# Query and key projections of the first 256 tokens ahead of the value projections, in a transformer block on eight cores

### What is the reference?

```python
x = x + attention(layernorm_channels(x))   # 8 heads of 64, 1024 tokens
#   q, k, v = xs @ W.T + b ; softmax(q k / 8) v ; @ Wo.T + bo
t = tokens(x)
t = t + ffn(layernorm_tokens(t))           # two small nets, one-hot adds
```

### Which lines change?

The head weights of heads 0 and 1 are loaded ahead of the value weights. Their high parts are made by ScalarE and their low parts by VectorE (x0, x1), where GpSimd made both before (W0 v0 W1 v1). The projections of the two heads are cut into six pieces instead of four: for each head tokens 0 to 255, 256 to 511 and 512 to 1023. The two pieces of tokens 0 to 255 (Q0, Q1) stand ahead of the second pair of token transposes and of the first values, and go to the banks of the values; the value tiles 0 and 1 then wait for these banks. Head 1's last piece (Q5) stands behind the first scores. The passes of a piece wait one by one for the parts that they read.

```diff
 FRONT = {
-    "tensor": """Z9 T0 T1 Z12 T2 T3 B0 B1 a0 a1 T4 T5 B2 B3 b0 b1 T6 T7 V2 B4 B5 V3 B6 B7 Q0 V4 Q1 Q2 V5 Q3 P0 P1 V6
-        A0 t0 V7 A1 t1 A2 t2""",
-    "scalar": """M0 N0 w2 w3 B0 B1 M1 N1 B2 B3 M2 V0 V1 N2 M3 V2 B4 B5 N3 V3 B6 B7 w5 Q0 V4 Q1 Q2 V5 Q3 P0 V6
-        A0 t0 A1 V7 t1 A2 t2""",
-    "vector": """D0 w4 T0 T1 N0 T2 T3 w0 w1 B0 B1 N1 s0 s1 T4 T5 N2 V0 B2 B3 V1 T6 T7 N3 V2 B4 B5 V3 B6 B7 Q0 V4 w5 Q1 Q2
-        V5 P0 Q3 r0 P1 V6 A0 t0 r2 V7 A1 t1 A2 t2""",
-    "gpsimd": """g1 w2 w3 g3 W0 v0 W1 v1 W2 v2 W3 v3 A0 A1 A2""",
+    "tensor": """Z9 T0 T1 Z12 B0 B1 Q0 Q1 T2 T3 a0 a1 T4 T5 b0 b1 B2 B3 V2 T6 T7 V3 B4 B5 Q2 B6 B7 V4 Q3 Q4 V5 P0 P1
+        Q5 V6 A0 t0 V7 A1 t1 A2 t2""",
+    "scalar": """x0 M0 N0 B0 B1 x1 w2 w3 Q0 Q1 M1 N1 V0 V1 B2 B3 M2 N2 V2 M3 N3 V3 B4 B5 Q2 B6 B7 w5 V4 Q3 Q4 V5 P0
+        Q5 V6 A0 t0 A1 V7 t1 A2 t2""",
+    "vector": """D0 w4 T0 T1 N0 x0 B0 B1 x1 w0 w1 Q0 Q1 T2 T3 N1 s0 s1 T4 T5 V0 V1 B2 B3 N2 V2 T6 T7 N3 V3 B4 B5 Q2
+        B6 B7 w5 V4 Q3 Q4 V5 P0 P1 Q5 r0 V6 A0 t0 r2 V7 A1 t1 A2 t2""",
+    "gpsimd": """g1 w2 w3 g3 W2 v2 W3 v3 A0 A1 A2""",
 }
+PIECES = [(0, 0, 256), (1, 0, 256), (0, 256, 512), (0, 512, 1024), (1, 256, 512), (1, 512, 1024)]
+LAST_PIECE = (4, 6)
...
     def duplicate_keys(h):
-        sp.wait_ge(S["f_qk_lo"], NCH * (h + 1))
+        sp.wait_ge(S["f_qk_lo"], LAST_PIECE[h])
...
+    head_weights(0)
+    head_weights(1)
     sp.dma_start(M["raw_wv"][:, 2:4, :], dram["wv"][:, 2:4, :]).then_inc(S["wv_in0"], 16)
     image(1)
     sp.dma_start(M["raw_wv"][:, 0:2, :], dram["wv"][:, 0:2, :]).then_inc(S["wv_in1"], 16)
-    head_weights(0)
     image(2)
-    head_weights(1)
     image(3)
...
-    return (B["pq0"], B["pq1"], B["pv1"], B["pq1"])[n]
+    h, first, last = PIECES[n]
+    return B[("pv0", "pv1", "pq0", "pq1", "pv1", "pq1")[n]][:, 0:last - first]
...
         elif kind in "Vab":
...
+            if n < 2 and first == 0:
+                pe.wait_ge(S["f_qk_lo"], n + 1)
...
         elif kind == "Q":
-            h, chunk = divmod(n, NCH)
-            if n < 2:
-                pe.wait_ge(S["f_lo"], HALF * (n + 1))
-                pe.wait_ge(S["f_norm"], 7 + n)
-            elif n == 2:
+            h, first, last = PIECES[n]
+            bank, tokens = qk_bank(B, n), slice(first, last)
+            if n == 2:
+                pe.wait_ge(S["f_norm"], 7)
+            elif n == 3:
+                pe.wait_ge(S["f_norm"], 8)
+            elif n == 4:
                 pe.wait_ge(S["f_vlo"], 4)
-            else:
-                pe.wait_ge(S["f_qk_lo"], 2)
+            elif n == 5:
+                pe.wait_ge(S["f_qk_lo"], 4)
+            pe.wait_ge(S["w_hi"], h + 1)
+            pe.wait_ge(S["f_hi"], last // P)
+            qk_passes(bank, WQ[h], tokens, 0, CT)
             pe.wait_ge(S["w_lo"], h + 1)
-            qk_passes(qk_bank(B, n), WQ[h], chunk, 0, 12).then_inc(S["f_qk"], 1)
+            qk_passes(bank, WQ[h], tokens, CT, 2 * CT)
+            pe.wait_ge(S["f_lo"], last // P)
+            qk_passes(bank, WQ[h], tokens, 2 * CT, 3 * CT).then_inc(S["f_qk"], 1)
...
+        elif kind == "x":
+            act.wait_ge(S["wqk1_in" if n else "wqk_in"], 16)
+            (q, raw_q), (k, raw_k) = head_halves(M["WQ"], M[f"raw_q{n}"], n)
+            act.activation(q[:, 0], raw_q, ACT.Copy, scale=QSCALE)
+            act.activation(k[:, 0], raw_k, ACT.Copy).then_inc(S["w_hi"], 1)
...
+        elif kind == "x":
+            dve.wait_ge(S["w_hi"], n + 1)
+            (q, raw_q), (k, raw_k) = head_halves(M["WQ"], M[f"raw_q{n}"], n)
+            dve.scalar_tensor_tensor(out=q[:, 1], in0=raw_q, scalar=QSCALE, in1=f32(q[:, 0]), op0=ALU.mult, op1=ALU.subtract)
+            dve.tensor_tensor(k[:, 1], raw_k, f32(k[:, 0]), ALU.subtract).then_inc(S["w_lo"], 1)
```

More of the change, by code:

```diff
@@ L436, in gpsimd_program @@
         elif kind == "W":
-            raw = M["raw_q1" if g == 1 else "raw_q0"]
-            if g == 1:
-                pool.wait_ge(S["wqk1_in"], 16)
-            else:
[L442 to L446, removed]
+            raw = M["raw_q0"]
+            pool.wait_ge(S["wqk_in"], 16 * g)
+            pool.tensor_scalar(halves(raw, 0), halves(raw, 0), QSCALE, 1.0, ALU.mult, ALU.mult).then_inc(S["w_scale"], 1)
+            if g < 4:
+                pool.wait_ge(S["f_qk"], LAST_PIECE[g - 2])
+            else:
                 pool.wait_ge(S["a_proj"], NCH * (g - 3))
-            pool.wait_ge(S["w_scale"], g + 1)
+            pool.wait_ge(S["w_scale"], g - 1)
             pool.tensor_copy(WQ[g % 2][:, 0, :, :], raw[:, :, :]).then_inc(S["w_hi"], 1)
         elif kind == "v":
-            raw = M["raw_q1" if g == 1 else "raw_q0"]
+            raw = M["raw_q0"]
             pool.wait_ge(S["w_hi"], g + 1)
@@ L520, in qk_bank, with head_halves @@
 def qk_bank(B, n):
-    return (B["pq0"], B["pq1"], B["pv1"], B["pq1"])[n]
+    h, first, last = PIECES[n]
+    return B[("pv0", "pv1", "pq0", "pq1", "pv1", "pq1")[n]][:, 0:last - first]
+def head_halves(WQ, raw, h):
+    return [(WQ[h][:, :, :, k * D:(k + 1) * D], halves(raw, k)) for k in range(2)]
 def row_bank(B, u):
@@ L553, in tensor_program, with qk_passes @@
     pJ, pO, py, pl = (B[n] for n in ("pJ", "pO", "py", "pl"))
-    def qk_passes(bank, W, chunk, first, last):
+    def qk_passes(bank, W, tokens, first, last):
         passes = [(w, xx, k) for w, xx in ((0, XH), (1, XH), (0, XL)) for k in range(CT)]
@@ L558, in qk_passes @@
             w, xx, k = passes[n]
-            mm = pe.matmul(bank[:, :], W[:, w, k, :], xx[:, k, chunk * 512:(chunk + 1) * 512],
-                           start=(n == 0), stop=(n == len(passes) - 1))
+            mm = pe.matmul(bank, W[:, w, k, :], xx[:, k, tokens], start=(n == 0), stop=(n == len(passes) - 1))
         return mm
@@ L614, in project @@
                 pe.wait_ge(S["a_proj_out"], NCH * (h - 2) + chunk)
-        mm = qk_passes(pJ, WQ[h % 2], chunk, first, last)
+        mm = qk_passes(pJ[:, :], WQ[h % 2], slice(chunk * 512, (chunk + 1) * 512), first, last)
         if last == 12:
@@ L760, in tensor_program @@
             first, last = {"V": (0, 12), "a": (0, 8), "b": (8, 12)}[kind]
-            if n == 7:
-                pe.wait_ge(S["f_qk_lo"], 3)
+            if n < 2 and first == 0:
+                pe.wait_ge(S["f_qk_lo"], n + 1)
+            elif n == 7:
+                pe.wait_ge(S["f_qk_lo"], 5)
             elif n >= 5:
@@ L962, in scalar_program @@
         elif kind == "Q":
-            h, chunk = divmod(n, NCH)
-            cs = slice(chunk * 512, (chunk + 1) * 512)
+            h, first, last = PIECES[n]
+            cs = slice(first, last)
             bank = qk_bank(B, n)
```

### What does the profiler show before the change?

One profiled execution on the slowest core, in us unless ns is written; L12 is line 12 of the kernel. 1 busy time (PEld: TensorE's weight loads), 2 busy tenths in 40 slices (PEclk: granted clock), 3 DMA queues, 4 the chain that ended last, 5 costly groups with the idle time before them and its releaser, 6 DMA issues.

```text
span 334.1 us, 4914 instructions; the slowest of 8 cores (331.1 to 334.1 us)
## 1 busy us (share of the span) xinstructions
PE 319.3 (96%) x1695; PEld 258.8 (77%) x1695; DVE 256.3 (77%) x508; ACT 221.2 (66%) x407; POOL 132.8 (40%) x129
## 2 busy tenths in 40 slices
PE   6899999999999999999999999989999999999993
PEld 5687888787878788888888888868788877757582
DVE  1688658978787778878878788898979798879552
ACT  1466436868677786876878768896666575456632
POOL 0323116243743552654554534574654343331200
PEclk9899999999999999999999999999999999999998
DMA  6920043003303224411410434358000000000006
GB/s 158 325 88 31 0 96 95 0 2 94 94 33 94 44 62 119 96 31 35 113 42 1 96 94 126 96 125 224 1 0 2 0 2 0 0 3 0 32 31 190
DMA packets 12313, 22.37 MB, mean 67 GB/s; under 512 B 1280, under 2 KB 3456, under 8 KB 12160
## 3 DMA queue, kind: packets, MB, share of 16 engines
q1 hardware_dynamic: 12288, 22.05, 25.1%
HBM read 9.46 MB, written 2.10 MB: 35 GB/s over the span
## 4 chain that ended last, share of the span: by engine, by line
PE 80%; DVE 10%; ACT 5%; DMA 2%; issue 2%; SPq 0%; ACTq 0%
PE pT L587 14%; PE pJ L559 9%; PE pO L603 8%; PE pO L604 8%; PE pS L577 8%; PE pS L576 8%; PE pJ L637 6%; PE pv L779 4%; PE pq L559 2%; DVE PL L1084 2%; DMA consts<-in_consts 2%; PE pv L730 1%; DVE OT L1068 1%; DVE OT L1067 1%; ACT OB L880 1%
## 5 line engine op out<-in xcount | busy, mean ns | idle before, releaser
L457 POOL TENSOR_SCALAR PR<-PR,rinv 128x1024 f32<-128x1024 f32 x64 | 72.0, 1125 | 113.5 <-DVE rinv L1058 113.5
L1084 DVE TENSOR_TENSOR PL<-pT,PH 128x512 fp32r<-128x512 f32 x128 | 82.2, 684 | 24.0 <-ACT PH L902 23.3
L902 ACT ACTIVATE PH<-pT 128x512 fp32r<-128x512 f32 x128 | 69.6, 596 | 42.2 <-PE pT L587 41.9
L1054 DVE TENSOR_REDUCE nmax<-pS 128x1 f32<-128x1024 f32 x64 | 78.0, 1218 | 11.8 <-PE pS L577 11.4
L871 ACT ACTIVATE PR<-pS,nmax 128x1024 f32<-128x1024 f32 x64 | 71.5, 1118 | 1.6 <-DVE nmax L1054 1.2
L587 PE MATMUL pT<-consts,PR 128*128 128x128 f32 x512 | 67.3, 274 | 2.7 <-DVE PL L1084 2.4
L587 PEld LDWEIGHTS pT<-consts,PR 128*128 128x128 f32 x512 | 58.8, 141 | 13.7 <-issue 4.8
L576 PE MATMUL pS<-KHL,QS 128*128 128x512 f32 x128 | 50.5, 395 | 0.2 <-ACT PR L871 0.2
L577 PE MATMUL pS<-KHL,QS 128*128 128x512 f32 x128 | 50.3, 393 | 0.0
L603 PE MATMUL pO<-PH,VS 128*128 128x512 f32 x120 | 48.7, 406 | 0.5 <-DVE OT L1068 0.5
L604 PE MATMUL pO<-PL,VS 128*128 128x512 f32 x120 | 47.3, 394 | 0.0
(11 more groups left out here) (208 smaller groups left out, 450.1 us busy)
## 6 DMA issues: line engine op xcount, KB each, us to landing
KHL<-HL SPq DMA_DIRECT2D x22, 256.0 KB, 3.6
QS<-HL SPq DMA_DIRECT2D x22, 128.0 KB, 3.0
X<-in_x_tokens SPq DMA_DIRECT2D x4, 512.0 KB, 9.6
raw_q<-in_wqk SPq DMA_DIRECT2D x8, 256.0 KB, 3.6
raw_wv<-in_wv SPq DMA_DIRECT2D x2, 512.0 KB, 8.2
KHL<-KHL SPq DMA_DIRECT2D x2, 512.0 KB, 4.3
raw_image<-in_wo SPq DMA_DIRECT2D x1, 1024.0 KB, 6.5
X<-in_x SPq DMA_DIRECT2D x2, 512.0 KB, 7.6
```

Source lines behind the costliest of these rows:

```text
L457: pool.tensor_scalar(PR[g % 2][:, :], PR[g % 2][:, :], M["rinv"][:, g:g + 1], 1.0, ALU.mult, ALU.mult)\
L902: act.activation(PH[ck % 2][:, 4 * half:4 * half + 4, (g % 4) * P:(g % 4 + 1) * P], pT[half][:, :].rearrange("p (k n) -> p k n", k=4), ACT ...
L1054: dve.tensor_reduce(nmax[:, g:g + 1], pS[g % 2][:, :], AX.X, ALU.max, negate=True).then_inc(S["a_max"], 1)
L1084: dve.tensor_tensor(PL[ck % 2][:, ks, qs], pT[half][:, :].rearrange("p (k n) -> p k n", k=4), f32(PH[ck % 2][:, ks, qs]), ALU.subtract).th ...
```

### How fast was the old version?

| | us |
|---|---|
| median of 3 runs | 339.06 (338.1 to 339.21) |
| the profiled execution's own time | 335.88 |
| its span, slowest core | 334.1 |
| spans of all cores | 331.1 to 334.1 |
| TensorE busy | 319.3 (96% of the span) |
| VectorE busy | 256.3 (77%) |
| ScalarE busy | 221.2 (66%) |
| GpSimd busy | 132.8 (40%) |

### What happened to the run time?

Run time went up by 2.5%.

The changed kernel takes 347.18 us (median) against 338.58 us beside it: the ratio is 1.0251, with a 95% interval of 1.0222 to 1.0281, or 8.5 us slower. Forecast were 344.3 us, in a range of 341.0 to 347.3. Some executions, 12 us and more longer, had a lower granted clock on cores of one die; the ratios here are of the other executions alone, while the medians are of all.

What follows compares the result with a forecast made beforehand. The prediction took TensorE to bound the rearranged stretch and the attention behind it. Its terms, +0.4 narrower pieces, +3.0 key copy, +2.5 front idle, -0.7 softmax lead, made about +5.2 us: 344.3 us, range 341.0 to 347.3.

Steps and rivals of the forecast that it cites:

- A wait of 3.0 us for the key copy: Before the first scores: TensorE waits about 3.0 us for head 0's keys, with only 4.25 us of work left in between.
- the old cover: Three projections of about 2.7 us each, said to stand between head 0's last projection and the first scores before the change.
- the sum: The forecast's total of its terms: +0.4 +3.0 +2.5 -0.7, about +5.2 us.
- The front loses 2.5 us of idle time: Ahead of the scores: VectorE's later statistics, normalisations and transposes idle TensorE 2.5 us, after what early projections fill.
- 0.4 us for the narrower pieces: In the projections: two of four 512-token projections become two 256-token ones each, estimated at 0.4 us more.
- 3.5 us were forecast for their statistics and what follows: In the front: VectorE's statistics of tokens 256 to 511, and the later normalisations and transposes, come some 3.5 us later.
- The reason given: In the front: VectorE takes over the low parts from GpSimd and evicts two projections before the statistics, some 3.5 us later.
- 0.7 us come back from a longer lead of the softmax: In the attention: softmax has a longer lead over the transposes, giving back up to 1 us, -0.7 in the total.
- The way to a faster time: Gapless front wins 1.5 us, key copy lands 2 us sooner, lead gives 1 us: 338.0 us; faster had chance 0.06.

### Why was the prediction right on the sign and short by 3 us?

The main cause of the 8.5 us, the largest that an experiment sets apart, is that the first scores lost their cover: from the end of head 0's last projection it takes 7.3 us until its keys are evicted and copied and the first score starts, and head 1's last projection no longer stands in that time. TensorE waited 3.1 us for the copy on every core. With that projection alone put back in front of the scores the changed kernel's ratio to the kernel before fell from 1.0251 to 1.0146, 3.6 us less, and with it alone put behind the scores the kernel before became 3.4 us slower (342.01 us, ratio 1.0100). These times hold everything that the order brings: the wait, the slower clock behind it, and a late reciprocal (below). The other 5 us lie in the front, where several causes act together. The measured 347.18 us lie just inside the end of the range, 347.3 us: two terms were too small or missing, and one had the wrong sign.

- **A wait of 3.0 us for the key copy: right.** It was the old time from projection to landing (7.3 us) less the work that now stands in it (4.25 us). Measured were 3.1 us, and the 7.3 us did not move. (One of the three projections named as the old cover is a value tile; its time is the same, and the sum does not change.)
- **A size that the sum left out: the clock behind the wait.** After the 3.1 us of idle time the granted clock over the scores was 0.57 in the slowest core (1.00 before), and the first eight score multiplications took 3.2 us to the start of the next work instead of 1.8. By the medians of the cores their starts lay within 2.8 us instead of 1.7; on one core they did not change. The sum had the wait and nothing for the work behind it.
- **The front loses 2.5 us of idle time and 0.4 us for the narrower pieces: right in kind, too small.** The first score moved from 47.6 to 53.4 us by the medians of the cores, although 2.8 us of projection had left the stretch ahead of it: 8.6 us of TensorE's time, 3.1 of them the copy and some 5.5 the front, against 2.9 forecast. This is the mis-sized term. Of it the 0.4 us fits: twelve multiplications of 256 columns took 1.5 us and twelve of 512 took 2.77, about 0.1 us more for each of the four narrow pieces. The idle time does not: TensorE's waits ahead of the first score, without loads, warm-up and the key copy, grew from 1.5 to 6.5 us by the medians. The normalisation of tokens 256 to 511 came 5.2 us later; 3.5 us were forecast for their statistics and what follows.
- **What made the front's part larger.** The reason given was VectorE's extra work: the low parts of the head weights, and two evictions ahead of the statistics. The four evictions of these two projections took 2.0 us in the slowest core. What the low parts cost is not shown: with the split given back to GpSimd nothing was won (ratio 1.0122 against 1.0094), but GpSimd's subtractions then ran beside VectorE's first normalisation, which came 1.6 us later. What the prediction left out is VectorE's two copies of value weights, which its new list puts ahead of the statistics of tokens 256 to 511. They ended 2.6 us later by the medians (17.3 against 14.7 us): they started 1.7 us later, and the pair grew by 0.9 us (by core from 1.0 to 2.6 us to 2.0 to 3.0 us). On five cores VectorE waited 0.2 to 0.9 us for their load, now behind 512 KB of head weights (before, two cores waited 1.0 to 1.1 us); on the other three the copies ran beside GpSimd's subtractions from the start and took 1.5 us each, against 0.38 us alone. With the load moved up and the subtractions held back, on top of the projection put back, 1.8 us of time went by the ratios (1.0146 to 1.0094, intervals that overlap a little). The Trainium skill, "SBUF — State Buffer", section "Who interferes with whom", says that VectorE's copies and casts can take a pair of SBUF ports which GpSimd shares, and that the engine that issues first holds the pair for its whole instruction while the other blocks. The trace agrees: 1.5 us beside GpSimd's two subtractions, 0.38 us without them.
- **0.7 us come back from a longer lead of the softmax: wrong.** Instead 0.74 us were lost on every core. In VectorE's new list the reciprocal of the first row sums stands behind the eviction of head 1's last projection. With that projection back in front of the scores this wait was gone. The changed kernel's timeline (slowest core) has the reciprocal at 64.51 us, though ScalarE had the sums at 59.26, and TensorE waited 0.74 us for the rows that GpSimd scales with it:

```profile
59.07 0.19 ACT L886 ACTIVATION_READ_ACCUMULATOR PR<-pS,nmax 128x1 f32 x1
...
63.72 0.76 DVE L1308 SCALAR_TENSOR_TENSOR KHL<-pq,consts,KHL 64x512 fp32r<-64x512 f32 x1
...
64.51 0.16 DVE L1078 RECIPROCAL rinv<-rsum 128x1 f32<-128x1 f32 x1
...
64.78 1.11 POOL L458 TENSOR_SCALAR PR<-PR,rinv 128x1024 f32<-128x1024 f32 x1 [1.21 <-DVE rinv L1078]
...
65.95 1.10 PE L593 MATMUL pT<-consts,PR 128*128 128x128 f32 x8 [0.74 <-POOL PR L458]
```

- **The way to a faster time did not occur.** It needed a front without gaps, a copy that lands 2 us sooner and a lead that counts. None of the three was seen.

What stays open: with the projections in their old order and the head weights early and split by ScalarE and VectorE, the kernel took 340.57 us, 2.4 us more than before by its ratio. That run also kept the first transposes back early and the value copies ahead of the statistics, so the 2.4 us are not the weights' alone. The late projection behind the scores cost 3.4 us in the kernel before; together these are 5.8 of 8.5 us. The remaining 2.7 us are put down to the early projections and to the parts acting together; this is argued and not shown, as no run had the early projections without the new weights. The traces show two waits that fit. A value tile waits for a bank that an early projection holds, 1.2 to 2.6 us on five cores of the changed kernel. And the third piece of the projections waits 1.9 us until ScalarE has normalised the token tile in its bank, on every core of the four kernels with six pieces and on none of the four kernels with four; on three cores of the changed kernel, the slowest among them, the granted clock fell after it (0.88 from 30 to 44 us). The transposes that come next need the same tile, so that part of these 1.9 us might be lost without the piece too. Of the value copies, the late load and GpSimd's subtractions were only undone together.

### What carries over to other kernels?

Before work is moved behind a wait, count what it covered: the time from a producer's end to the landing of its copy, less the work left between, is the new wait. Here the old trace gave 3.0 us, and 3.1 were measured. Ask too what the clock does behind such a wait: here the first eight multiplications needed 1.1 us more by the medians. An engine that looks free over a stretch may still stand in a list ahead of the step that all others wait for; read the order of the list, and not only its busy share.

### What did the runs show of the hardware that was not expected?

- TensorE's clock fell on some cores after a single wait of about 2 us: in the kernel before with only the late projection, the waits were 1.8 to 2.0 us on all eight cores. The first eight score multiplications began within 1.8 us on four cores, where the granted clock from 46 to 54 us was 1.00, and within 2.3 to 2.7 us on the other four, where it was 0.79.
- A copy of 128x512 from SBUF to SBUF on VectorE took 0.38 us by itself, with the subtractions held back. In the changed kernel's slowest core it took 1.5 us beside GpSimd's subtraction of the same size, and ended 0.3 us behind it (18.73 against 18.45 us for the second of the pair).
- With the split of the head weights given back to GpSimd, a VectorE step of only 128x2 elements took 1.03 us in the slowest core beside GpSimd's 128x512 subtraction (1.26 us). The same step took 0.17 us in the changed kernel.
